# Pacing the input loads of a four-layer graph network, and laying vectors out for each partition

## The diff under test

SyncE now waits, ahead of most loads, until a load three or four places earlier has landed; `spread_in` and `factors_in` are laid out by the host as 128 equal rows, one for each partition, where before one row was read 128 times.

```diff
             def load_spread(first, last, done):
-                eng.dma_start(spread[:, first:last], spread_in[:, first:last].broadcast_to([P, last - first]))\
-                   .then_inc(done, 16)
+                eng.dma_start(spread[:, first:last], spread_in[:, first:last]).then_inc(done, 16)
...
             load_xT(0)
             load_w0("q")
             load_w0("k")
+            eng.wait_ge(xT_loaded[0], 16)
             load_xT(1)
+            eng.wait_ge(w0_loaded["q"], 16)
             load_w0("v")
+            eng.wait_ge(w0_loaded["k"], 16)
             eng.dma_start(adjT[0][:, :, :], adjT_in[:, 0:G, :]).then_inc(adjT_loaded[0], 16)
             load_spread(0, SPREAD_EARLY, early_loaded)
+            eng.wait_ge(xT_loaded[1], 16)
             load_xT(2)
+            eng.wait_ge(w0_loaded["v"], 16)
             eng.dma_start(w1[:, :, :], w1_in).then_inc(w1_loaded, 16)
             for q in range(GROUPS):
                 part = slice(q * G, (q + 1) * G)
+                eng.wait_ge(x_loaded[q - 1] if q else xT_loaded[2], 16)
                 if q > 2:
                     load_xT(q)
                 if q:
                     eng.dma_start(adjT[q][:, :, :], adjT_in[:, part, :]).then_inc(adjT_loaded[q], 16)
                 eng.dma_start(row[q][:, :, :], x_in[:, part, :]).then_inc(x_loaded[q], 16)
                 eng.dma_start(adj[q][:, :, :], adj_in[:, part, :]).then_inc(adj_loaded[q], 16)
+            eng.wait_ge(x_loaded[GROUPS - 1], 16)
             eng.dma_start(w2[:, :, :], w2_in).then_inc(w2_loaded, 16)
             load_spread(SPREAD_EARLY, SPREAD_WIDTH, late_loaded)
             for k in ("W0Q", "W0K", "W0V"):
                 eng.wait_ge(late_split[k], 1)
-            eng.dma_start(w0[:, 0:len(FACTORS) * D],
-                          factors_in.broadcast_to([P, len(FACTORS) * D])).then_inc(factors_loaded, 16)
+            eng.wait_ge(w2_loaded, 16)
+            eng.dma_start(w0[:, 0:len(FACTORS) * D], factors_in).then_inc(factors_loaded, 16)
+            eng.wait_ge(late_loaded, 16)
             eng.dma_start(w3[:, :, :], w3_in).then_inc(w3_loaded, 16)
...
-def joined(*vectors):
-
-    return np.concatenate([vector.reshape(1, -1) for vector in vectors], axis=1)
+def on_each_partition(*vectors):
+
+    return np.ascontiguousarray(np.broadcast_to(np.concatenate([vector.reshape(-1) for vector in vectors]),
+                                                (P, sum(vector.size for vector in vectors))))
```

More of the change, by code:

```diff
@@ L1067 @@
                                  w(3, "bq"), w(3, "bk"), w(0, "w_g")[:D], w(0, "w_g")[D:], np.full(D, w(0, "b_g"))),
-        "spread_in": joined(w(0, "b_v"), w(2, "q_b"), w(2, "k_b"), w(3, "bv"), w(3, "bo"), w(3, "gamma"),
+        "spread_in": on_each_partition(w(0, "b_v"), w(2, "q_b"), w(2, "k_b"), w(3, "bv"), w(3, "bo"), w(3, "gamma"),
                             w(3, "beta")),
-        "factors_in": joined(w(1, "bq"), w(1, "bk"), w(2, "fc_b"), w(2, "q_w"), w(2, "k_w")),
+        "factors_in": on_each_partition(w(1, "bq"), w(1, "bk"), w(2, "fc_b"), w(2, "q_w"), w(2, "k_w")),
     }
```

## The program it belongs to

```python
x = L0(x, adj)   # 8-head attention, scores + gates + log(adj + 1e-9), softmax, + x
x = L1(x, adj)   # one-head masked attention on x, @ Wc, + x, layer norm (gamma, beta)
x = L2(x, adj)   # p = x @ fc_w.T + fc_b; logits (p @ q_w + q_b) + (p @ k_w + k_b).T,
                 # masked, leaky, softmax @ p, + x
x = L3(x, adj)   # 8-head attention, scores + log(max(adj, 1e-8)), out @ Wo.T + bo, + x, layer norm
```

## Where the time went without the edit

| what | value |
|---|---|
| time, median of 3 runs | 157.65 us (156.81 to 163.92) |
| profiled execution, its own time | 155.5 us |
| span of its slowest core (core 0) | 154.0 us; the eight cores 151.1 to 154.0 |
| granted TensorE clock, mean of each core | 0.944 to 0.966 |
| busy: PE, DVE, ACT, POOL | 132.6, 113.2, 99.6, 49.9 us |
| DMA engines' mean busy share | 0.9 or more in slices 2 to 8 of 40, then 0.8, then 0 until the stores |
| loads and stores (q1) | 4320 packets, 8.65 MB |
| median from issue to landing: xT (256 KB) | 9.2 us |
| the same: adj (128 KB), w3 (1024 KB), factors (640 KB) | 8.2, 17.3, 13.0 us |

### Profiler output for the unedited kernel

One profiled execution on the slowest core, in us unless ns is written; L12 is line 12 of the kernel. 1 busy time (PEld: TensorE's weight loads), 2 busy tenths in 40 slices (PEclk: granted clock), 3 DMA queues, 4 the chain that ended last, 5 costly groups with the idle time before them and its releaser, 6 DMA issues.

```text
span 154.0 us, 6210 instructions; the slowest of 8 cores (151.1 to 154.0 us)
## 1 busy us (share of the span) xinstructions
PE 132.6 (86%) x2236; PEld 124.7 (81%) x2236; DVE 113.2 (74%) x327; ACT 99.6 (65%) x317; POOL 49.9 (32%) x66
## 2 busy tenths in 40 slices
PE   5498999938999899999999999999999999967300
PEld 5387999938999889889989999988999999955200
DVE  3240485554578978898895859889978998998873
ACT  3317499690839695599967889758884972853020
POOL 1113240303659976073073333001500260055000
PEclk9969999996899999999999999999999999999855
DMA  3999999980000000000000000000000001000212
GB/s 70 199 124 267 325 277 259 211 242 21 4 0 6 0 4 4 4 4 0 0 9 0 4 0 0 6 2 4 0 4 4 2 6 63 14 0 4 68 70 68
DMA packets 4494, 9.06 MB, mean 59 GB/s; under 512 B 624, under 2 KB 2032, under 8 KB 4336
## 3 DMA queue, kind: packets, MB, share of 16 engines
q1 hardware_dynamic: 4320, 8.65, 22.6%
q10 hardware_dynamic: 144, 0.01, 0.1%
HBM read 7.61 MB, written 1.05 MB: 56 GB/s over the span
## 4 chain that ended last, share of the span: by engine, by line
PE 61%; DVE 14%; issue 10%; DMA 6%; POOL 4%; DVEq 1%; SPq 1%; ACT 0%; POOLq 0%; ACTq 0%
PE psum L848 16%; PE psum L860 15%; PE psum L901 7%; DMA xT<-xT_in 6%; PE psum L915 5%; PE psum L828 5%; PE psum L883 4%; DVE pT L613 3%; PE psum L1020 2%; PE psum L892 2%; PE psum L986 2%; PE psum L1002 2%; DVE stats L576 1%; POOL far L390 1%; DVE products L570 1%
## 5 line engine op out<-in xcount | busy, mean ns | idle before, releaser
L472 ACT ACTIVATE expS<-psum,negmax 128x128 f32<-128x128 f32 x128 | 36.2, 400 | 8.7 <-DVE negmax L600 8.3
L364 POOL TENSOR_TENSOR loT<-xT,hiT 128x256 fp32r<-128x256 f32 x24 | 17.3, 734 | 58.1 <-ACT hiT L519 23.8
L613 DVE SCALAR_TENSOR_TENSOR pT<-adjT,psum 128x512 f32<-128x512 f32 x32 | 20.9, 681 | 5.5 <-PE psum L901 4.8
L600 DVE TENSOR_REDUCE negmax<-psum 128x4 f32<-128x512 f32 x32 | 20.5, 683 | 4.9 <-PE psum L892 4.4
L901 PE MATMUL psum<-ident,expS 128*128 128x128 f32 x128 | 18.4, 278 | 0.0
L915 PE MATMUL psum<-v,pT 128*32 128x33 f32 x1024 | 11.6, 198 | 4.5 <-issue 2.8
L915 PEld LDWEIGHTS psum<-v,pT 128*32 128x32 f32 x1024 | 10.3, 109 | 6.4 <-issue 3.8
L901 PEld LDWEIGHTS psum<-ident,expS 128*128 128x128 f32 x128 | 14.9, 143 | 0.6 <-ACT expS L472 0.2
L883 PE MATMUL psum<-keysT,queriesT 32*128 32x128 f32 x256 | 11.5, 282 | 0.2 <-ACT keysT L429 0.2
L429 ACT ACTIVATE queriesT<-psum,columns 128x256 f32<-128x256 f32 x16 | 7.5, 481 | 5.4 <-PE psum L848 5.1
L508 ACT ACTIVATE rlog<-mv,eps 128x2 f32<-128x2 f32 (+1 forms) x9 | 2.8, 311 | 11.6 <-DVE mv L579 11.6
(11 more groups left out here) (180 smaller groups left out, 391.1 us busy)
## 6 DMA issues: line engine op xcount, KB each, us to landing
xT<-xT_in SPq DMA_DIRECT2D x4, 256.0 KB, 9.2
row<-x_in SPq DMA_DIRECT2D x4, 256.0 KB, 8.5
w<-w_in SPq DMA_DIRECT2D x1, 1024.0 KB, 17.3
w<-w_in SPq DMA_DIRECT2D x1, 769.0 KB, 12.4
w<-w_in SPq DMA_DIRECT2D x3, 256.0 KB, 5.9
out<-row SPq DMA_DIRECT2D x3, 256.0 KB, 2.7
w<-factors_in SPq DMA_DIRECT2D x1, 640.0 KB, 13.0
spread<-spread_in SPq DMA_DIRECT2D x1, 513.0 KB, 11.6
```

What stands on the lines that cost most here:

```text
L364: return eng.tensor_tensor(lo, src, hi.bitcast(fp32), ALU.subtract).then_inc(done, 1)
L472: last = act(expS[c][:, k, g, :], tiles[:, c, k, g, :], ACT.Exp, bias=negmax[:, c, k, g:g + 1])
L600: eng.reduce_max(negmax[:, c].rearrange("p c g -> p (c g)"), tiles[:, c].rearrange("p c g j -> p (c g) j"), axis=AX.X, negate=True).then_i ...
L613: eng.scalar_tensor_tensor(out=pT[n % OUTS][c][:, :, :, :].rearrange("p c g j -> p c (g j)"), in0=flat(adjT[q][:, :, :]).unsqueeze(1).broa ...
```

## Timing with the edit

Change in run time: +1.2%.

| | before | after |
|---|---|---|
| median of 20 runs | 156.69 us (155.31 to 163.92) | 158.65 us (156.46 to 167.88) |
| ratio, with 95% interval | | 1.0116 (1.0083 to 1.015) |
| profiled execution, its own time | 155.5 us | 159.34 us |
| span of its slowest core, and of all | 154.0 us (151.1 to 154.0) | 157.7 us (151.2 to 157.7) |
| DMA queue q1, share of 16 engines' span | 22.6% | 19.5% |

The change made the kernel slower by 1.2%, where a gain had been forecast. The loss is under 2%, but its interval lies wholly above 1.

A forecast was written before the change was run, and what follows sets the result against it. TensorE, busy 87.34 of 90 us from 50 to 140 us, was taken as the bound, leaving gains only before 40 us. 157.65 - 1.6 (start) - 2.2 (half the hole) = 153.85 us; predicted 153.8 us, range 151.2 to 157.0.

The forecast's parts named there:

- The idle time between a landing and the next issue should cost no engine anything: Loads in the middle of the queue: needed well after they land, so pauses between loads were given no cost.
- strongest way to slower: Engines idle between loads, factors and third weights arrive after 40 us, VectorE and ScalarE stop: about 161 us, chance 0.06 slower.
- The same bytes and packets, so the layout brings nothing: Broadcast vectors laid out for each partition: they keep their bytes and packets, so no gain was counted.
- The hole of 2.8 us in TensorE's work: TensorE's stop amid the attention products, plus 1.7 us of slow clock: 4.5 us, blamed on late instructions, half counted, 2.2 us.
- The start: Gate weights and first quarters of xT: first quarter and columns about 1 us sooner, 0.6 us wait removed, together 1.6 us.
- TensorE's order passes a gain or loss of the first 40 us on to the end: TensorE's order is fixed, so whatever is gained before 40 us should reach the end almost whole.

## Looking back

### Why the prediction was wrong

The forecast was 153.8 us, faster; measured were 158.65 us, 1.2% slower (1.0083 to 1.015). The main cause is one of the added waits. The waits at the start look back three or four loads, as the description of the change has it of all of them. But the wait in the loop over the four groups, like the three behind the loop, looks back only two. It lets only about one group's loads be in flight, and each round of 384 to 768 KB then costs 2.9 to 5.1 us on the slowest core. At 16 to 28 us the DMA engines ran at a share of 0.47 and 143 GB/s where before they ran at 1.05 and 277 GB/s. With that one wait set back by a group, and all others left in, the kernel took 153.27 us, 0.984 of before. Without the loop's wait neither the waits at the start (0.983 of before) nor the last three (0.982) cost anything that could be measured against the new layout alone (0.981). With the loop's waits left in and the three behind them removed the median of five runs was 158.54 us (155.61 to 166.94); by the median span of all cores, 149.0 us with the layout alone, 152.3 us with those three removed and 154.3 us with all waits, the three add an estimated 2.0 of 5.3 us, and they do so only behind a paced loop.

- **"The idle time between a landing and the next issue should cost no engine anything" was the step that failed.** It was said without a sum over the chain of loads. In the profile after, that chain is the critical one on the slowest core up to 44 us: VectorE comes to the factors at 38 us and gets them at 44, TensorE waits 4.6 us for what VectorE makes of them, and the 5.4 us after that run at a granted clock of 0.50 (the lower level, 1.2 GHz). On other cores the last quarter of `xT` is the one that is late: ScalarE waits 6.7 us for it on one core, and TensorE 5.2 us in turn. All eight cores wait for both, 0.6 to 6.0 us for the factors, 0.9 to 6.7 us for the quarter. Before, no core waited for the factors, and three waited 1.7 to 2.8 us for the quarter. The forecast had named late factors as its strongest way to slower and gave it 161 us and 6 chances in 100 for a loss of over 2%; nothing in it weighed that way against the rows. That its 42 chances in 100 for a change within 2% came true is luck: they were meant for a smaller gain.
- **"The same bytes and packets, so the layout brings nothing" failed too, the other way.** With the layout alone the kernel took 152.28 us, 0.981 of before (0.972 to 0.990). On the slowest core the time of the queue of loads and stores fell from 34.8 to 28.3 us of 16 engines with the same packets and bytes. So the change is a gain of 1.9% with a loss of 3.1% upon it (1.0116 / 0.981 = 1.031); all the waits with the vectors spread from one row took 162.08 us, 1.043. A forecast of no gain from the waits and 1.9% from the layout would have been near for every kernel here that leaves the loop's wait out or sets it back.
- **The hole of 2.8 us in TensorE's work, counted half, went, as forecast.** After the change nothing over 0.4 us is left of it on any core. But it needs no waits to shrink: with the layout alone it is 0 to 1.1 us. Its cause was guessed to be instructions that come late behind queued data. The records agree with the first half of that. One queue fetches instructions in packets of 16 KB, 18 in all; the profile does not name its engine, and it is taken for TensorE's, which has 4472 of the 6210 instructions. On the slowest core of the kernel before, one such packet starts at 32.7 us, inside the hole, takes 0.94 us, and TensorE goes on 1.4 us after its end, at 35.08. On the six other cores with the hole, and on the four that keep a smaller one with the layout alone, TensorE goes on 1.0 to 1.5 us after the end of such a packet, too. That queued data makes the packet late is not shown: no run moved the instructions alone.
- **The start, forecast 1.6 us sooner because fewer loads are in flight, was not earned.** With the five waits at the start and the layout the kernel took 0.983 of before, with the layout alone 0.981. In the profile after, the first quarter of `xT` is used at 4.45 to 4.93 us on four cores and at 7.16 to 7.81 us on the other four, where before it was 5.88 to 7.04 us on seven; the metric is the slowest core, and that one starts later.
- **That TensorE's order passes a gain or loss of the first 40 us on to the end held.** On the slowest core of after the new stop of 4.6 us and the slow stretch behind it (5.4 us at half the clock, 2.7 us) cost 7.3 us; the hole that went had cost 2.8 us, and the slow clock behind it 1.7 us, on the slowest core of before; the gate weights came 1.3 us later (3.6 against 2.3 us of waiting). 7.3 - 4.5 + 1.3 = 4.1 us, against 3.7 us between the two spans (157.7 and 154.0). These are two different cores, so the sum is an estimate.
- **Two figures that it started from were off, without weight for the outcome.** The loads are 7.6 MB, not 8.0 MB (the 8.65 MB of the queue hold 1.05 MB of stores), and the time before was 157.65 us as the median of three runs, 156.69 us as that of twenty.

The Trainium skill, page "DMA: Bandwidth & Descriptors", section "Anatomy of one DMA — SWDGE (gpsimd) path", gives a DMA a fixed part of about 2.0 us and then its bytes at 436 GB/s, for transfers that GpSimd issues; these are issued by SyncE. By it, a round of 512 KB, moved as one transfer, would be an estimated 3.2 us. The trace agrees in size: in the two rounds of that size of the loop the rows take 4.01 and 2.88 us from issue to landing. At the end of the same kernel, with little else in flight, stores of 128 and 256 KB land after 1.8 and 2.1 us, so that by these two rows an estimated 1.5 us of a store do not depend on its size; for loads no run here shows it.

### What to carry to other kernels

A wait that paces a queue is to be sized by what it leaves in flight: add up the rounds, each at its time from issue to landing, and compare the landing of the last load with the time at which an engine, in its order, comes to it. Here the waits with one group in flight cost 3.1%, and with two they cost nothing that could be measured. Waits that cost nothing by themselves can cost something behind one that does, as the last three here. And a full queue is worth a look at the loads in it before it is paced: laying the spread vectors out once for each partition gave 1.9% here with no wait at all.

### What the runs showed of the hardware that was not expected

- A row of HBM read for all 128 partitions by one load was slower here than 128 rows of the same content. Packets, bytes and sizes are the same; the time of the queue of loads and stores is 34.8 against 28.3 us on the slowest core. With all waits in place the difference stays: a packet of the factors took 367 to 547 ns on average on the eight cores from one row and 257 to 336 ns from 128. Loads that stand beside them in the queue also got faster: by the DMA records packets of 2048 bytes, none of them the vectors', took 130 to 166 ns on average before and 121 to 142 ns with the layout alone, while the median one took 84 ns in both, so that it is a part of the packets that is held up. Why the repeated read is slow no run tells.
- The first quarter of `xT` is used at very different times with the same three loads of the queue in flight: at 4.5 to 4.9 us on four cores of the profile after and at 7.2 to 7.8 us on the other four, and anywhere from 3.9 to 7.1 us on the cores of the kernel with the loop's wait set back. What decides it stays open.
